# One sequence of 64 attention units in a two-layer kernel, by stage, batch and head, with the other batch's work beside it

## The edit

The two stages become one sequence of 64 units, ordered by stage, then batch, then head, written out in full. What lay between the stages, ahead of the first and behind the second is done batch by batch: the batch that is not in attention at the time has its transposes, projections and sums done in single pieces between the blocks of the other ("beside"), in the same ring of two PSUM slots as the A blocks. Its normalisations go to GpSimd, with a power in place of square root and reciprocal, and so does the split of its queries and keys into parts. Only batch 0 is projected before the first unit; only batch 1's output work stays behind the last. Query and key rows are loaded for one batch at a time, into 8 slots, four units ahead. The bias table, now all 128 partitions in one transfer, and the skewed parts are loaded for every unit in place of every head, both on the sync queue, the table behind the skewed parts. The rows of -1 that the keys need come from a small tile by DMA. The loop of the experts is written out. The diff, cut to its core:

```diff
-    SUM_LOADS = 5 + 2 * 4
+    SUM_LOADS = 5
     HP = P // 2
-    UB = 8
+    NU = 2 * U
+    LEAD = 4
+    SLOTS = 8
     TAW = 2 * L - P
     SKW = 2 * L - 32
     VM = 32
+    W = L // 4
...
+        FIRST = (1, H + 1, 2 * H + 1)
+        LATE = 3 * H + 1
+        def beside(n, kb):
+            for k, first in enumerate(FIRST):
+                p = n - first
+                if k and p == 0 and kb in (3, 6):
+                    return "natural", 2 * (k - 1) + (kb == 6)
+                if p == 4 and kb == 6:
+                    return "turn", k
+                if p == 5 and kb == 1:
+                    return "qk", 2 * k
+                if p == 5 and kb == 3:
+                    return "v", k
+                if p == 5 and kb == 5:
+                    return "qk", 2 * k + 1
+            p = n - LATE
+            if p == 0 and kb in (3, 6):
+                return "natural", 4 + (kb == 6)
+            if p == 1 and kb == 2:
+                return "turn", 3
+            if p == 1 and kb == 5:
+                return "proj", 0
+            if p == 4 and kb == 2:
+                return "turn", 4
+            if p == 4 and kb == 5:
+                return "gate", 0
+            return None
+        ring_order = [("block", QB * m + qb) for m in range(2) for qb in range(QB)]
+        for n in range(NU):
+            for kb in range(QB):
+                if n + 2 < NU:
+                    ring_order.append(("block", QB * (n + 2) + kb))
+                if beside(n, kb):
+                    ring_order.append(beside(n, kb))
...
+        def table_of(queue, n):
+            row = bias_dram[head_of(n):head_of(n) + 1, 0:TAW]
+            src = bass.AP(row.tensor, row.offset, [[1, P], [1, TAW]])
+            queue.dma_start(bias_tab[:, n % 2, :], src).then_inc(tab_loaded[n % 2], 16)
+        def skew_of(queue, n):
+            row = bp_dram[head_of(n):head_of(n) + 1, 0, 0:SKW]
             src = bass.AP(row.tensor, row.offset, [[1, 32], [2 * L, 3], [1, SKW]])
-            queue.dma_start(skew[0:96, slot, 0:SKW], src).then_inc(skew_loaded[slot], 16)
+            queue.dma_start(skew[0:96, n % 3, 0:SKW], src).then_inc(skew_loaded[n % 3], 16)
...
+                one = [d[a][h:h + 1, 0, 0, b * L:(b + 1) * L] for d in (qp_dram, kp_dram)]
+                last = kp_dram[a][h:h + 1, 2, :, b * L:(b + 1) * L]
+                q_lo = qp_dram[a][h:h + 1, :, 0, b * L:(b + 1) * L]
+                for f in range(2):
+                    for r in range(2):
+                        sp.dma_start(q_rows[f * HP + 3 * DH * r:f * HP + 3 * DH * (r + 1), slot, :],
+                                     bass.AP(one[0].tensor, one[0].offset, [[T, 3 * DH], [1, L]])).then_inc(rows_loaded[slot], 16)
+                    sp.dma_start(q_rows[f * HP + 6 * DH:f * HP + KR, slot, :],
+                                 q_lo.rearrange("o d n -> (o d) n")).then_inc(rows_loaded[slot], 16)
+                    sp.dma_start(k_rows[f * HP:f * HP + 6 * DH, slot, :],
+                                 bass.AP(one[1].tensor, one[1].offset, [[T, 2 * DH], [0, 3], [1, L]])).then_inc(rows_loaded[slot], 16)
+                    sp.dma_start(k_rows[f * HP + 6 * DH:f * HP + KR, slot, :],
+                                 last.rearrange("o d n -> (o d) n")).then_inc(rows_loaded[slot], 16)
...
-                def body(i, first=False, last=False):
-                    for ul in range(UB):
-                        u = UB * i + ul
-                        hl = ul // B
-                        if a == 0 and not (last and hl >= 2):
-                            if ul % B == 0:
-                                sp.wait_ge(max_done[0], QB * (u + B))
-                            table_of(sp, 4 * i + hl + 2, hl % 2, ul % B)
-                        if not (first and ul == 0):
-                            store_sums(a, u - 1, (ul - 1) % B)
-                        if not (last and ul == UB - 1):
-                            maxima_of(a, u + 1, ul + 1)
-                        if last and ul in (2, 3):
-                            load_sums(a, ul - 2, 0, H - UB // B)
-                        if last and ul >= 2:
-                            load_sums(a, ul % B, (u - 2) // B, 1)
-                        if a == 0 and ul % B == 0 and not (first and ul == 0) and not (last and hl == 3):
-                            sp.wait_ge(sb_done[0], 2 * QB * u)
-                            skew_of(sp, 4 * i + hl + 1, (hl + 1) % 2)
-                        if first and ul < B:
-                            rows_of(a, ul + 2, ul + 2, qk_loaded[a][ul + 2])
-                        elif not (last and ul >= B):
-                            if ul % B == 0:
-                                sp.wait_ge(sb_done[a], 2 * QB * u)
-                            rows_of(a, 4 * i + hl + 3, (hl + 3) % 4, qk_loaded[a][(hl + 3) % 4], which=(ul % B,))
-                        if a == 1 and first:
-                            experts_of(ul)
-                body(0, first=True)
-                for i in range(1, U // UB - 1):
-                    body(i)
-                body(U // UB - 1, last=True)
-                load_sums(a, 0, H - 1, 1)
-                store_sums(a, U - 1, 1)
-                load_sums(a, 1, H - 1, 1)
...
+            for n in range(NU):
+                if n + 2 < U:
+                    if n:
+                        sp.wait_ge(sb_done, 2 * QB * n)
+                    skew_of(sp, n + 2)
+                if n + 3 < U:
+                    sp.wait_ge(max_done, QB * (n + 2))
+                    table_of(sp, n + 3)
+                if n:
+                    store_sums(n - 1)
+                if n + 1 < NU:
+                    maxima_of(n + 1)
+                for k, first in enumerate(FIRST):
+                    if n == first + 7:
+                        store_parts(k + 1, 0)
+                    if n == first + 8:
+                        store_parts(k + 1, 1)
+                if n + LEAD < NU:
+                    if n + LEAD >= SLOTS:
+                        sp.wait_ge(sb_done, 2 * QB * (n + LEAD - SLOTS + 1))
+                    rows_of(n + LEAD)
+                if n in (H, 2 * H, 3 * H):
+                    load_sums(n // H - 1)
+                if U < n <= U + E:
+                    experts_of(n - U - 1)
+                if n == LATE + 4:
+                    store_tokens(0, 8)
+            store_sums(NU - 1)
+            load_sums(3)
+            store_tokens(1, 9)
...
+            def normalise(k, b, src, dst):
+                rstd_of(k, b)
+                pool.wait_ge(ln_rstd, k + 1)
+                for t in range(b * TB, (b + 1) * TB):
+                    nc.gpsimd.tensor_scalar(dst[:, t, :], src[:, t, :], meanvar[:, t, 0:1], rstd[:, t:t + 1],
+                                            ALU.subtract, ALU.mult).then_inc(ln_done[k], 1)
...
+            for n in range(NU):
+                if n + 1 < NU:
+                    split_maxima(n + 1)
+                    v_of(n + 1)
+                for k, first in enumerate(FIRST):
+                    p = n - first
+                    if k and p == 1:
+                        normalise(3 * k - 1, k - 1, norm, norm)
+                        add_to_x(3 * k - 1, k - 1)
+                    if k and p == 3:
+                        normalise(3 * k, k - 1, x_res, y_res)
+                    if p == 4:
+                        if k:
+                            normalise(3 * k + 1, k - 1, y_res, norm)
+                        else:
+                            normalise(1, 1, x_res, norm)
+                    if p in (6, 7):
+                        for s in range(2):
+                            split_parts(k + 1, p - 6, s)
+                if n == LATE + 2:
+                    normalise(8, 0, y_res, norm)
...
+            for n in range(NU):
+                m = n + 2
+                pe.wait_ge(mrow_loaded[n % 2], 32 * (n // 2 + 1))
+                if stage_of(n) == 0:
+                    pe.wait_ge(skew_loaded[n % 3], 16 * (n // 3 + 1))
+                if m < NU:
+                    rows_ready(m)
+                for kb in range(QB):
+                    for f in range(2):
+                        b_bank_free(entry(n, kb, f))
+                        ins = scores_b(n, kb, f)
+                        if stage_of(n) == 1:
+                            ins.then_inc(sb_done, 1)
+                        if m < NU:
+                            if f == 0:
+                                slot_free(("block", QB * m + kb))
+                            ins = scores_a(m, kb, 1 - f)
+                    if m < NU:
+                        ins.then_inc(sa_done, 1)
+                    if stage_of(n) == 0:
+                        for f in range(2):
+                            bias_b(n, kb, f)
+                    if kb < 2:
+                        if n:
+                            pe.wait_ge(exp_done, 2 * (QB * (n - 1) + kb + 6) + 2)
+                            weigh_v(n - 1, kb + 6)
+                    else:
+                        if kb == 2:
```

(151 more changed lines are left out.)

1234 lines of the change are left out of this document (543 added, 691 removed).

## The computation

```python
# x: (2, 1024, 128)
def attn(x, w_in, ...):                      # first attention
    k_, v_, q_ = split(x @ w_in.T)           # 16 heads of 8
    logits = q @ k.T * scale + bias[head, i - j]
    return softmax(logits) @ v

def ffn(x, ...):
    x = x + msa(layernorm(x) * w + b) @ w_proj      # second attention, no bias
    x = x + experts(layernorm(x) * w + b)           # best of 8 experts, 128 -> 512 -> 128, gelu
    return x

x = x + layernorm(attn(layernorm(x)))
x = x + layernorm(ffn(layernorm(x)))
```

## The kernel as it stood

| what | value |
|---|---|
| time, median of 3 runs | 986.47 us |
| profiled execution, its own time | 982.59 us |
| its span | 980.9 us |
| TensorE, VectorE, ScalarE, GpSimd busy | 85%, 77%, 66%, 14% of the span |
| exponentials, 128x512 on ScalarE | 1,024 of 597 ns |
| row maxima with the bias on VectorE, first stage | 256 of 1,224 ns, from 52.4 us to 453.0 us |
| load of half a bias table (480 KB), issue to landing | 4.3 us least, 5.7 us median, 9.1 us most |
| store of one unit's sums (128 KB), issue to landing | 1.7 us |
| skewed bias of one head in bf16 (378 KB) | 3.8 us |
| issues of one head's query rows (6) and key rows (4), both batches | 2.4 us and 2.2 us of the sync queue |

### Its profile

One profiled execution on the slowest core, in us unless ns is written; L12 is line 12 of the kernel. 1 busy time (PEld: TensorE's weight loads), 2 busy tenths in 40 slices (PEclk: granted clock), 3 DMA queues, 4 the chain that ended last, 5 costly groups with the idle time before them and its releaser, 6 DMA issues.

```text
span 980.9 us, 22683 instructions
## 1 busy us (share of the span) xinstructions
PE 830.7 (85%) x9011; PEld 315.4 (32%) x9011; DVE 750.7 (77%) x1211; ACT 648.3 (66%) x1272; POOL 136.7 (14%) x376
## 2 busy tenths in 40 slices
PE   2449999999999999999735799999999999974770
PEld 1203333333333333333312122222222222354760
DVE  6477777777777777774297899999999999266544
ACT  5406777677777777777434499999999999710222
POOL 8100000000000000000010011011010110003772
PEclk9758999999999999999967599999999999975995
DMA  2654434444444443330005365322222121010123
GB/s 62 173 157 104 120 95 109 105 106 107 107 98 110 107 106 93 87 86 16 16 1 152 81 149 134 105 69 70 65 66 70 58 69 42 24 44 19 50 49 94
DMA packets 55609, 82.79 MB, mean 84 GB/s; under 512 B 12336, under 2 KB 42480, under 8 KB 55504
## 3 DMA queue, kind: packets, MB, share of 16 engines
q1 hardware_dynamic: 53648, 76.57, 29.6%
q0 software_dynamic: 1472, 3.02, 1.3%
q10 hardware_dynamic: 384, 1.76, 0.6%
HBM read 62.31 MB, written 19.01 MB: 83 GB/s over the span
## 4 chain that ended last, share of the span: by engine, by line
PE 65%; ACT 9%; DVE 7%; POOL 4%; issue 4%; DMA 2%; SPq 1%; DVEq 0%; POOLq 0%
PE bank L1155 22%; PE bank L1200 17%; PE bank L1207 14%; PE bank L1147 8%; ACT prob_mem L737 8%; POOL moe_out L653 2%; POOL prob_mem L642 2%; DVE stats L796 1%; DVE norm L810 1%; DVE unit_max L879 1%; PE bank L1362 1%; DMA prob_mem<-tokens,gather_u 1%; DVE meanvar L799 1%; PE bank L1372 1%; DMA k_parts<-prob_mem 0%
## 5 line engine op out<-in xcount | busy, mean ns | idle before, releaser
L737 ACT ACTIVATE prob_mem<-bank 128x512 f32<-128x512 f32 x1024 | 556.1, 597 | 137.8 <-PE bank L1207 120.3
L876 DVE CUSTOM_DVE_ANT_0 y_res<-bank,tables 128x1024 bf16<-128x1024 f32 x256 | 312.3, 1224 | 99.5 <-PE bank L1147 94.3
L1155 PE MATMUL bank<-prob_mem,v_ring 128*32 128x256 f32 x4096 | 320.2, 387 | 4.6 <-issue 2.6
L879 DVE TENSOR_REDUCE unit_max<-bank 128x1 f32<-128x1024 f32 x256 | 293.2, 1216 | 13.8 <-PE bank L1147 10.7
L1147 PE MATMUL bank<-k_rows,q_rows 56*128 56x512 bf16 x512 | 161.2, 418 | 44.6 <-DMA k_rows<-k_parts 30.2
L1200 PE MATMUL bank<-q_rows,k_rows 59*128 59x512 bf16 x512 | 164.2, 391 | 2.3 <-ACT prob_mem L737 0.7
L1200 PE MATMUL bank<-more_rows 59*128 59x512 bf16 x512 | 158.9, 383 | 3.1 <-ACT prob_mem L737 1.1
L1147 PE MATMUL bank<-more_rows 56*128 56x512 bf16 x512 | 159.0, 382 | 0.0
L1207 PE MATMUL bank<-feat,flip 96*32 96x512 bf16 x2048 | 158.8, 387 | 0.0
L1155 PEld LDWEIGHTS bank<-prob_mem,v_ring 128*32 128x32 f32 x4096 | 102.2, 109 | 159.8 <-ACT prob_mem L737 72.9
L598 POOL CAST max_parts<-unit_max 128x8 bf16<-128x8 f32 x64 | 12.1, 189 | 689.7 <-DVE unit_max L876 386.1
(11 more groups left out here) (160 smaller groups left out, 571.5 us busy)
## 6 DMA issues: line engine op xcount, KB each, us to landing
tables<-bias_rows SPq DMA_DIRECT2D x30, 480.0 KB, 5.3
unit_sums<-o_ring SPq DMA_DIRECT2D x64, 128.0 KB, 1.7
more_rows<-q_parts SPq DMA_DIRECT2D x64, 96.0 KB
more_rows<-k_parts SPq DMA_DIRECT2D x32, 192.0 KB
q_rows<-q_parts SPq DMA_DIRECT2D x56, 96.0 KB
k_rows<-k_parts SPq DMA_DIRECT2D x28, 192.0 KB
feat<-bias_parts SPq DMA_DIRECT2D x14, 378.0 KB, 3.8
w_moe<-in_L_ffn_w_dram SPq DMA_DIRECT2D x16, 256.0 KB, 3.8
```

Source lines behind the costliest of these rows:

```text
L737: nc.scalar.activation(prob[:, kb, half * N:(half + 1) * N], b_bank(entry(ul, kb, half)), ACT.Exp).then_inc(exp_done[a], 1)
L876: nc.vector.tensor_tensor_reduce(out=no_use[qb % 2], in0=scores, in1=bias, scale=1.0, scalar=LEAST, op0=ALU.add, op1=ALU.max, accum_out=un ...
L879: nc.vector.tensor_reduce(unit_max[:, slot, qb:qb + 1], scores, AX.X, ALU.max).then_inc(max_done[1], 1)
L1155: ins = nc.tensor.matmul(AV[VM * c:VM * (c + 1), :], v_ring[:, head_slot, b * QB + kb, :], prob[:, kb, c * W:(c + 1) * W], start=(kb == 0) ...
```

## A guess before measuring

The prediction took TensorE as the bound in the first stage and TensorE, VectorE and ScalarE as all full in the second. Its terms gave 986 - 92 + 42 + 10 = 946 us; it stated 944 us, 918 to 978 us.

## Timing with the edit

New time over old: 0.9951, so close to no change.

The changed kernel took 982.88 us (971.71 to 986.60, 16 runs) beside 986.25 us of the kernel before: a ratio of 0.9951 (0.9932 to 0.9970). The ratio leaves out three of the 16 runs that count as slow (986.45 to 986.60 us); with them the medians give 0.9966. A gain of some 40 us had been forecast; one of 3 to 5 us is there. The profiled execution of after took 984.63 us at a span of 982.9 us, so its trace lies 2.0 us above the traced span of before, 980.9 us. It shows where the gain went, not the last few microseconds of it.

What follows compares the result with a forecast made beforehand.

Steps and rivals of the forecast that it cites:

- the price of the work beside the blocks: Side work between blocks: some 8 us per batch in the first stage, some 26 us in the second, about +42 us.
- the queue's term: Sync queue, first stage: maxima's store behind doubled table and parts, 0 to 1.5 us a unit, mean 0.3, so +10 us.
- If the maxima came too late in every unit: Strongest opposite case: first-stage units over 14 us instead of 12.5, some 55 us instead of 10, about 991 us; slower 0.11.
- The gap between the stages: From the first stage's last exponential to the second stage's first weighing by the values: 77 us goes.
- Ahead of the first unit: At the kernel's start, projecting half the tokens goes, estimated at 8 us.
- Behind the last unit: At the kernel's end, half the output work goes: another 8 us less an exposed load of the last sums.

## Review

### Why the prediction was wrong

The terms of the prediction added up to 946 us. It stated 944 us, with 918 us as the low and 978 us as the high end, and 982.88 us was measured, 3.4 us below the kernel before.

**The step that failed is the price of the work beside the blocks.** This is the work of the batch that is not in attention, put between the blocks of the other. It was counted as engine time: what TensorE needs and its stalls in the ring of two PSUM slots in the first stage, what VectorE and ScalarE need in the second, 42 us. The 64 attention units took 87.2 us longer, and 79.3 us without the four in which TensorE waited for the maxima rows, which belong to the queue's term. What was missing is that in this kernel a long or late piece of side work stands, in its engine's program order, ahead of what the next unit needs, and that TensorE's clock falls behind such waits. Two such places are shown by runs:

- GpSimd, busy for 14% of the span before, had been given the normalisations. A normalisation of one batch holds it for 8 to 11 us at a stretch (1.67 us for the power of 8 columns, 0.79 us for each of eight tiles, 2.5 us for two additions), of a unit of 9.3 or 12.5 us. The split of the next unit's maxima, 0.9 us of work, stood behind it, and TensorE waited 2.55, 4.97 and 3.54 us for it in three units, which together became 19.8 us longer. In one more unit VectorE waited 2.73 us for GpSimd's tiles. With five of the eight normalisations cut in two, with the split between, and the later steps moved by one or two units, the kernel took 949.48 us, 33.4 us less. This is the main cause. TensorE's products are the same in both; in the traces, 36 us apart, some 20 us of the saving are idle time of TensorE, and 16 us are shorter busy time for the same products, at a mean granted clock of 1.00 in place of 0.97. The edit cut and moved at once, so how much each did is open; in the units with the transposes and projections, which it also spread wider, the kernel gained 3.7 us.
- The sums of a finished batch were loaded behind ten issues of query and key rows, and TensorE reached their transposes first. With nothing changed but the load put ahead of the rows the kernel took 971.48 us, 11.4 us less.

With both, the kernel took 943.86 us, 39.0 us less than the change as made. The units are then 47.6 us longer than before, and some 6 us of it are waits for the maxima rows. In the rest TensorE never waits longer than 0.95 us at a time, so these 41 us are nearly all engine time: that part was estimated well at 42 us, and the waits were put at nothing.

A wait could cost about twice its length, by TensorE's clock. One of 2.55 us for the split maxima made a unit 5.4 us longer, and one of 2.25 us for the sums made one 7.0 us longer, of which 2.9 us stayed when the wait was gone; a clock of 0.50 to 0.55 was granted for some 6 us behind each. But it did not always. In the first of these units the kernel with the sums loaded ahead of the rows waited 2.26 us for the split, kept a clock of 1.00, and was 2.1 us longer; with most bias tables left out it waited 2.56 us and was 4.0 us longer. So the clock's share of such a wait differs from kernel to kernel.

**The queue: the delay and the size right, the place not.** It was said that the maxima would come back later behind tables and skewed parts, and that this would cost 0 to 1.5 us a unit, 10 us in all. The store of the maxima took 4.75 us instead of 1.29 to come through, but the steady units stayed at 12.54 us. With 30 of 32 tables left out the kernel took 975.20 us, 7.7 us less: 4.7 us of it in the traces in the three units of the first stage in which TensorE had waited for the maxima, 4.9 us in one in which it had waited for the sums. That the total is near 10 us is in part luck, for a fourth unit that waited is in the second stage, without tables. If the maxima came too late in every unit, the kernel would have ended near 991 us, the prediction said; 982.88 us looks like it, but is not that way.

**The gap between the stages: right.** 77 us less were said; the step from the last unit of the first stage to the first of the second went from 85.04 to 9.26 us, 75.8 us less.

**Ahead of the first unit: too low.** A gain of 8 us was said and 14.9 us came. Which part of the start gave the other 7 us was not followed. Without them the kernel would have ended at some 990 us (an estimate: 982.88 and 6.9 us), so that it is faster than before at all is luck.

**Behind the last unit: wrong in sign.** A gain of 7 us was said for it, the rest of the written-out program included; it became 5.5 us longer. Half the work is gone, but what is left is one chain. The chain of waits of after, behind the last exponential:

```profile
848.88 0.60 ACT prob_mem L822
...
851.06 1.69 DMA unit_sums<-o_ring
...
855.32 2.56 DMA prob_mem<-unit_sums
857.89 0.04 issue
857.93 0.60 PE bank L1222 x4
```

Between the copy of the last sums and their first transpose lie 6.9 us of store, issues and load, in which nothing else is to be done. Before, the other batch's sums were already there and were transposed from 851.1 us on, right behind the last exponential. From the end of the last exponential to the first gather of the experts it is 42.0 us now and 41.9 us before. The experts' part behind it is 3.4 us longer in this trace (from 891.5 us to the end, where it was from 892.9); the chain names "another core or an unknown queue" for 4.3 us of it, which was not followed. The last 2 us are none of this part: before, the last sums were copied 3.1 us behind the last exponential, now 1.2 us.

The two errors at the ends, 7 us too pessimistic and 12 us too optimistic, leave some 6 us. The units account for 35 us of what is missing (87.2 us for 52, the queue's 10 included), the gap for 1. So it is for the most part the waits.

**What the work beside does cost.** Some of it, as the chain of waits of after has it in units 21 and 22: transposes of a batch, queries and keys of 512 tokens (two lines of two products), values, one after the other on TensorE.

```profile
356.77 1.08 PE bank L1128 x8
...
362.75 1.05 PE bank L1247 x2
363.80 0.86 PE bank L1248 x2
...
368.46 1.98 PE bank L1133 x16
```

With the second pair of queries and keys that is 6.9 us of an engine that had none to spare, and the two units took 8.3 us longer. With the normalisations in parts and these pieces two units later and further apart, the two units that hold them were still 7.2 us longer. So most of it did not come back with another order.

### What to carry to other kernels

Work that fills an engine's idle time was paid for here not by its length but by what stood behind it in that engine's order: look for the longest uninterrupted piece, here 10.9 us on GpSimd, and hold it against the time by which the next small but urgent step, here a split of 0.9 us, has to be out. Cut long pieces so that the urgent step comes between, and issue what a dense engine will wait for ahead of what has units of slack. And count a wait of the dense matrix engine at up to about twice its length when the trace shows its clock fall behind such waits.

### What the runs showed of the hardware that was not expected

- A wait of only 2.25 to 2.55 us in an otherwise full stretch could make TensorE's granted clock fall to 0.50, where it stayed for some 6 us of full work. The length of the wait alone did not decide it. In the same trace the clock stayed at 1.00 behind a wait of 2.06 us. In the unit where 2.55 us had cost the clock it stayed at 1.00 behind 2.26 us once the sums were loaded first. With most tables left out it fell to 0.50 behind 1.85 us, and with the normalisations in parts it stayed at 1.00 behind another of 1.85 us.
- GpSimd took 1,667 ns for a power of 128x8 values, as twelve instructions show, and 790 to 800 ns for subtracting and multiplying a tile of 128x128 by two values per partition, where VectorE took 346 ns for the same form. That is 2.3 times. The Trainium skill ("GPSIMD Engine Reference", 4.1 Engine selection) has one-input operations as roughly at line rate and two-input ones about twice slower. The measurement decides for the first: this one-input form isn't, at this size. A cast of 128x512 values, also one input and four times as many, took 613 ns on GpSimd, so it is this form that is slow and not one input as such. For the second the trace agrees: the addition of 128x512 took 1,263 ns on GpSimd and 690 ns on VectorE.
- The store of the maxima (6 KB), issued behind 1.3 MB of tables and skewed parts and 128 KB of sums on the same queue, took 4.75 us until the load that waits for it went out. It took 1.41 us without the 960 KB table among them.
